# Cutting two large replication loads into twelve small ones that are issued between the unit loads of a selective scan

## The chip, the cores and the metric

One core of a Trainium2 chip runs the whole kernel. The metric is the device time of one execution in microseconds (us). The time of the kernel before is the median of three runs.

## The reference, cut to what matters

The layer works on two images of 512 channels and 64 x 64 positions. It has two parts: a Mamba layer, and a mixture of eight experts with two chosen per token. The change lies in the Mamba layer's scan. For each image (b), each of 1024 inner channels (d), each of 16 states (n), and 4096 positions in order (t):

```
def step(h, inp):
    u_t, d_t, b_t, c_t = inp
    dA = jnp.exp(d_t[..., None] * A)
    dBu = (d_t * u_t)[..., None] * b_t[:, None, :]
    h = dA * h + dBu
    y = jnp.einsum('bdn,bn->bd', h, c_t)
    return (h, y)
...
y = y + u * D_skip
y = y * jax.nn.silu(z)
out = y @ out_proj_w.T
```

The rows b_t and c_t (B and C below) depend on the image and the position and are the same for all 1024 channels. The result is added to the input, and the experts work on the sum.

## The kernel before, in words

The program has four stages with a barrier between them. Stage A makes u, z and the 64 rows `xdbl` (32 rows for delta, 16 of B, 16 of C) and writes them to HBM. Stage B is the scan with the output projection. Stage C sorts the tokens to experts, and stage D is the experts. Only SyncE's queue (SP) of stage B is changed, with one waiting count on GpSimd (POOL) and one on VectorE (DVE).

**Groups, units, slots.** Stage B takes 256 positions of one image at a time; that is a group, (q, b) with q from 0 to 15 and b 0 or 1, so 32 groups, g = 2q + b. A group has eight units c = 0 to 7, one for each 128 channels, and a unit has two slots of eight states each, s = 2c + h. The code of every engine is one fixed order over these slots.

- DVE in each slot: the scan (`tensor_tensor_scan`, L1425) over 8 states x 257 columns, then the input of the next slot (`inputs`, L1410 and L1414, which reads the replicated B). After the scan of slot 2c+1 it first takes du of unit c+1 over to PSUM (`move_du`, L1399), and behind the inputs it gates unit c-2 (`gate`, L1436, which reads z). Statistics of a finished group and the router's logits are put in at a few slots.
- ACT: the exponentials for dA (L859), keeping of the last state (L851), u times D_skip (`skip`, L867), copies.
- POOL: at slot 2c, ahead of its other work, du = delta x u of unit c+1 (`input_u`, L555); in every slot the product with the replicated C (`times_c`, L563). Ten steps of the logarithm for the next group's delta stand at slots 3 to 14 (L571, L578, L583), and the normalisation of the finished group at slots 12 and 13 (L616, L618).
- PE: sums over the states by transposes into PSUM (L1096), the turn back (L1108), the products of the next group's delta (L1080), and at slots 2 to 5 the output product of the group before (L1124, L1129; it adds the residual x1).

**The DMA queue.** SP issues all loads and stores of stage B in one written order, and waits in that order:

- `load_unit(q, b, c)`: u and z of a unit, 128 KB each, into one of four buffers (`RING = 4`). It waits until unit c-4 is gated. So unit c is asked for when slot 2c-3 of DVE ends, and DVE wants its du behind the scan of slot 2c-1.
- `load_bc`: B and C of the next group, each read from HBM once for every one of the 128 partitions: 16 rows of 256 positions x 128 partitions, 2 MB each. There are two buffers of each, for b = 0 and 1.
- `load_dt`: the 32 rows for delta of group g+2. `load_xt`: the residual input of group g-1 into `x1`. `store_group`: the two results of group g-2 (x1 and tn, 512 KB each) to HBM; it waits for POOL's normalisation.

In `group_b` of SP, behind `load_unit` of unit 0 stands `store_group`, behind unit 1 `load_xt`, behind unit 2 `load_dt`, and behind unit 3 `load_bc` whole. The functions that the diff touches:

Of the kernel before, what the change touches and what calls it, by code (L numbers as in the profile page):

```python
# [20 lines left out]
P = 128  # L21
# [3 lines left out]
TC = 256  # L25
# [44 lines left out]
def at_least(eng, sem, value):  # L70

    if isinstance(value, int) and value <= 0:
        return
    eng.wait_ge(sem, value)


def metaformer_layer(nc, x, x_tok, ln_w, ln_b, in_wT, conv_w, conv_b, xp_wT, dt_wT, dt_b, A_log, D_skip,
# [5 lines left out]
    CI = DI // P  # L83
    NTAP = conv_w.shape[1] // CI
    HALO = NTAP - 1
    NS = A_log.shape[1] // CI
    R = dt_wT.shape[0]
    XD = xp_wT.shape[1]
    NE, _, HID = w1.shape
    HM = HID // P  # L90
    CAP = int(CAPACITY_FACTOR * T / NE)
# [11 lines left out]
    xdbl_d = nc.dram_tensor("xdbl_d", [XD, T], F32).ap()  # L103
    tn_d = nc.dram_tensor("tn_d", [T, DIM], F32).ap()

    with ExitStack() as ctx:
        sems = {}

        def sem(name):
            if name not in sems:  # L110
                sems[name] = ctx.enter_context(nc.semaphore(name))
            return sems[name]
# [23 lines left out]

        in_w, in_w_r = arena.take_both(KD * 2 * DI, "p (k m) -> p k m", k=KD)
        _, in_hi_r = arena.take_both(KD * 2 * DI, "p (k m) -> p k m", k=KD)
        xp_w = arena.take(CI * XD).rearrange("p (c m) -> p c m", c=CI)
        cw = arena.take(CI * NTAP)  # L140
# [15 lines left out]
        def tok(q, b):  # L156

            return bass.ds(q * TC + b * L, TC)
# [49 lines left out]

        PE_DT = (0, 1, 6, 7)
        PE_OUT = (2, 4)
        PE_TR = (8, 10)
# [15 lines left out]
        def before(q, b):  # L229
            return (q, 0) if b else (q - 1, 1)  # L230

        def after(q, b):
            return (q + 1, 0) if b else (q, 1)

        def first_pair(q):
            return isinstance(q, int) and q == 0

        def last_pair(q):
            return isinstance(q, int) and q == STEPS - 1

        def seg(t):
            return t.rearrange("p (n t) -> p n t", n=HN)

        arena.back_to(LASTING)
        _, w1_hi_r = arena.take_both(KD * HID, "p (k m) -> p k m", k=KD)
        w1_lo, w1_lo_r = arena.take_both(KD * HID, "p (k m) -> p k m", k=KD)
        _, w2_hi_r = arena.take_both(HM * DIM, "p (h m) -> p h m", h=HM)
# [102 lines left out]
        def _(sp):  # L352
# [61 lines left out]
            def load_dt(q, b):  # L414

                at_least(sp, sem("B_dt_multiplied"), 4 * (2 * q + b - 1))
                sp.dma_start(dtT[b][0:R, :], xdbl_d[0:R, tok(q, b)]).then_inc(sem(f"B_dt_loaded{b}"), 16)

            def load_bc(q, b):

                n = NB * CI * q + CI * b
                at_least(sp, sem("B_scanned"), 2 * (n - CI))
                at_least(sp, sem("B_c_multiplied"), 2 * (n - CI))
                for rep, r0 in ((Brep, R), (Crep, R + NS)):
                    src = xdbl_d[r0:r0 + NS, tok(q, b)].rearrange("(a n) t -> a n t", a=1)
                    sp.dma_start(rep[b], src.broadcast_to([P, NS, TC])).then_inc(sem(f"B_bc_loaded{b}"), 16)

            def load_unit(q, b, c):
                n = NB * CI * q + CI * b + c
                at_least(sp, sem("B_gated"), n - RING + 1)  # L430
                r = c % RING
                for t, d in ((u_t, u_d), (z_t, z_d)):
                    sp.dma_start(t[r], d[c * P:(c + 1) * P, tok(q, b)]).then_inc(sem(f"B_uz_loaded{r}"), 16)  # L433
# [5 lines left out]
            def store_group(q, b):  # L439
                g = 2 * q + b  # L440
                sp.wait_ge(sem("B_normed"), TT * (g + 1))
                for t, d in ((x1, out), (tn, tn_d)):
                    sp.dma_start(d[tile_rows(q, b), :].rearrange("(a p) m -> p a m", p=P), t)\
                        .then_inc(sem("B_tokens_stored"), 16)

            def load_xt(q, b):

                at_least(sp, sem("B_tokens_stored"), 32 * (2 * q + b))
                sp.dma_start(x1, x_tok[tile_rows(q, b), :].rearrange("(a p) m -> p a m", p=P))\
                    .then_inc(sem("B_xt_loaded"), 16)  # L450

            def group_b(q, b, first, last):
                for c in range(CI):
                    load_unit(q, b, c)
                    if c == 0 and not first_pair(q):
                        store_group(q - 1, b)
                    if c == 1 and not first:
                        load_xt(*before(q, b))
                    if c == 2 and not last_pair(q):
                        load_dt(q + 1, b)  # L460
                    if c == 3 and not last:
                        load_bc(*after(q, b))

            for b in range(NB):
                load_dt(0, b)
            load_bc(0, 0)
            for b in range(NB):
                group_b(0, b, b == 0, False)
            with sp.Fori(1, STEPS - 1) as q:
# [36 lines left out]
        def _(pool):  # L506
# [50 lines left out]
            def times_c(q, b, c, h):  # L557
                m = 2 * (NB * CI * q + CI * b + c) + h
                if c == 0 and h == 0:
                    pool.wait_ge(sem(f"B_bc_loaded{b}"), 32 * (q + 1))  # L560
                pool.wait_ge(sem("B_state_kept"), m + 1)
                hv = seg(hb[(2 * c + h) % 4])[:, :, 1:SEG]
                pool.tensor_tensor(hv, hv, Crep[b][:, h * HN:(h + 1) * HN, :], ALU.mult)\  # L563
                    .then_inc(sem("B_c_multiplied"), 1)
# [438 lines left out]
        def _(pe):  # L1003
# [65 lines left out]
            def dt_product(q, b, r):  # L1069

                g = 2 * q + b
                if r == 0:
                    pe.wait_ge(sem(f"B_dt_loaded{b}"), 16 * (q + 1))
                else:
                    pe.wait_ge(sem("B_abs"), 4 * g + r)
                if r == 2:
                    at_least(pe, sem("B_x1_copied"), TT * (g - 1))
                for a in range(2):
                    c = 2 * r + a
                    ins = pe.matmul(misc_ps[:, a * TC:(a + 1) * TC],  # L1080
                                    dt_w[:, c * P:(c + 1) * P], dtT[b], start=True, stop=True)
                ins.then_inc(sem("B_dt_multiplied"), 1)

            def sums(q, b, c, h):

                n = NB * CI * q + CI * b + c
                if h == 0:
                    at_least(pe, sem("B_yT_copied"), n)
                    pe.wait_ge(sem("B_skip"), n + 1)
                    for a in range(TT):  # L1090
                        pe.matmul(yT_ps[:, a * P:(a + 1) * P], u_t[c % RING][:, a * P:(a + 1) * P], ident,
                                  start=(a == 0), stop=False, is_transpose=True, skip_group_check=True)
                pe.wait_ge(sem("B_c_multiplied"), 2 * n + h + 1)
                for k in range(HN):
                    for a in range(TT):
                        ins = pe.matmul(yT_ps[:, a * P:(a + 1) * P],  # L1096
                                        seg(hb[(2 * c + h) % 4])[:, k, 1 + a * P:1 + (a + 1) * P], ident,
                                        start=False, stop=(h == 1 and k == HN - 1 and a == TT - 1),
                                        is_transpose=True, skip_group_check=True)
                ins.then_inc(sem("B_summed"), 1)  # L1100
# [48 lines left out]
            def group_b(q, b, first, last):  # L1149
                g = 2 * q + b  # L1150
                for c in range(CI):
                    for h in range(2):
# [8 lines left out]
                        sums(q, b, c, h)  # L1161
                        if not last and s in PE_DT:
                            dt_product(*after(q, b), PE_DT.index(s))
                        if not first:
# [129 lines left out]
        def _(dve):  # L1294
# [107 lines left out]
            def inputs(q, b, c, h):  # L1402

                n = NB * CI * q + CI * b + c
                m = 2 * n + h
                if c == 0 and h == 0:
                    dve.wait_ge(sem(f"B_bc_loaded{b}"), 32 * (q + 1))
                at_least(dve, sem("B_scanned"), m)
                at_least(dve, sem("B_state_kept"), m + 1 - 2 * NB * CI)
                dve.tensor_tensor(dbu[:, :, 0], one.broadcast_to([P, HN]), state[:, b, c, h * HN:(h + 1) * HN],  # L1410
                                  ALU.mult).then_inc(sem("B_carried"), 1)
                if h == 0:
                    dve.wait_ge(sem("B_du_moved"), n + 1)
                dve.tensor_tensor(dbu[:, :, 1:SEG],  # L1414
                                  du_ps.rearrange("p (o t) -> p o t", o=1).broadcast_to([P, HN, TC]),
                                  Brep[b][:, h * HN:(h + 1) * HN, :], ALU.mult).then_inc(sem("B_started"), 1)
# [388 lines left out]
```

## Time and profile before

| what | value |
|---|---|
| median of three runs | 7478.15 us (7474.11 to 7478.18) |
| the profiled execution: its time / its span | 7494.11 us / 7492.4 us |
| DVE busy over the span | 5027.0 us (67%) |
| PE busy over the span | 5247.4 us (70%) |
| ACT and POOL busy over the span | 3641.0 us (49%) and 3589.7 us (48%) |
| stage B | from about 1008 to 5413 us of the span |

Read it in this way: the busy shares are means over four stages, and stage B has its own. A row of waits says which engine stood still before which instruction, what ended the wait, the total, how often, and the longest. In a timeline a row is a start, a duration and an instruction, with the idle time before it in brackets. SPq rows are the issues of DMAs; the duration there is how long SP took to hand the DMA over, not how long the data took.

### The profile page before, as it was taken

How to read it: one execution, taken by the hardware profiler on the slowest of the kernel's cores; microseconds unless marked ns; L12 is line 12 of the kernel's file. 1: busy time of each engine (PE TensorE's matmuls, PEld its weight loads, DVE VectorE, ACT ScalarE, POOL GpSimd, SP SyncE). 2: the span in 40 equal slices, each digit the busy share in tenths (PEclk: the TensorE clock that was granted, in tenths of full speed). 3: DMA queues.
4: the chain of work that ended last, by engine and by line, in shares of the span. 5: the costliest groups of instructions: out<-in, count | busy, mean ns of one | idle time of the engine just before them, and what ended most of it. 6: DMA issues, size and time to landing. Idle time of an engine off the chain costs nothing.

```text
span 7492.4 us, 81074 instructions
## 1 busy us (share of the span) xinstructions
PE 5247.4 (70%) x27178; PEld 4305.7 (57%) x27178; DVE 5027.0 (67%) x4107; ACT 3641.0 (49%) x7638; POOL 3589.7 (48%) x1671
## 2 busy tenths in 40 slices
PE   7999955655655556555555565555529999999999
PEld 5666634444444444444444444444418888988888
DVE  5566648878888788788887887878783333233332
ACT  3333346656666566566665665666402333333332
POOL 1111137767677687676776777768511111111111
PEclk9999967777776777667777776777759999999999
DMA  2222242222322322223223232232101222112220
GB/s 92 87 96 87 86 100 43 64 61 55 65 51 57 67 52 61 57 57 66 48 60 65 55 59 56 57 67 48 67 12 22 70 65 68 45 45 69 70 65 11
DMA packets 380186, 454.70 MB, mean 61 GB/s; under 512 B 25267, under 2 KB 306995, under 8 KB 379410
## 3 DMA queue, kind: packets, MB, share of 16 engines
q1 hardware_dynamic: 359826, 414.82, 22.5%
q0 software_dynamic: 20096, 36.68, 2.7%
q8 instruction: 126, 2.06, 0.1%
q14 instruction: 138, 1.13, 0.1%
HBM read 332.12 MB, written 122.88 MB: 61 GB/s over the span
## 4 chain that ended last, share of the span: by engine, by line
PE 25%; POOL 20%; issue 16%; DVE 12%; DMA 7%; SPq 5%; POOLq 0%; DVEq 0%; ACT 0%; ACTq 0%
POOL buffer L563 11%; DMA buffer<-z_d 7%; DVE banks L1414 5%; SPq L433 5%; PE banks L1269 4%; PE banks L1251 4%; PE banks L1253 4%; PE banks L1271 4%; PE banks L1270 4%; PE banks L1252 4%; DVE buffer L1425 4%; POOL buffer L578 3%; POOL buffer L555 1%; POOL buffer L571 1%; POOL buffer L583 1%
## 5 line engine op out<-in xcount | busy, mean ns | idle before, releaser
L1425 DVE TENSOR_TENSOR_SCAN buffer<-buffer,banks 128x2056 f32<-128x2056 f32 x512 | 2269.0, 4432 | 30.1 <-DVE banks L1414 6.2
L563 POOL TENSOR_TENSOR buffer<-buffer 128x2048 f32<-128x2048 f32 x512 | 2135.9, 4174 | 262.7 <-ACT buffer L851 244.7
L859 ACT ACTIVATE buffer<-buffer 128x256 f32<-128x256 f32 x4096 | 1685.4, 495 | 2.5 <-issue 1.7
L1096 PE MATMUL banks<-buffer 128*128 128x128 f32 x8192 | 1451.7, 353 | 198.4 <-POOL buffer L563 197.7
L1096 PEld LDWEIGHTS banks<-buffer 128*128 128x128 f32 x8192 | 1360.7, 189 | 291.7 <-POOL buffer L563 246.6
L1108 PE MATMUL banks<-buffer 128*128 128x128 f32 x512 | 167.6, 428 | 1632.5 <-DVE buffer L1436 1627.1
L1414 DVE TENSOR_TENSOR banks<-banks,buffer 128x2048 f32<-128x2048 f32 x512 | 1174.8, 2295 | 0.2 <-issue 0.2
L1108 PEld LDWEIGHTS banks<-buffer 128*128 128x128 f32 x512 | 71.3, 195 | 1747.9 <-DVE buffer L1436 1687.9
L708 POOL DMA_INDIRECT out_dram<-buffer x80 | 130.4, 1630 | 1583.5 <-DVE buffer L1730 1212.7
L973 ACT ACTIVATE buffer<-banks,buffer 128x256 f32<-128x256 f32 (+1 forms) x640 | 296.6, 466 | 1197.8 <-PE banks L1253 1197.8
L1251 PE MATMUL banks<-buffer 128*128 128x256 f32 (+1 forms) x2560 | 713.9, 279 | 3.4 <-issue 1.9
L1253 PE MATMUL banks<-buffer 128*128 128x256 f32 (+1 forms) x2560 | 713.4, 279 | 0.0
L1252 PE MATMUL banks<-buffer 128*128 128x256 f32 (+1 forms) x2560 | 712.7, 278 | 0.0
L1706 DVE TENSOR_TENSOR buffer<-buffer 128x512 fp32r<-128x512 f32 (+1 forms) x320 | 215.4, 673 | 654.6 <-ACT buffer L977 654.6
L555 POOL TENSOR_TENSOR buffer<-buffer 128x256 f32<-128x256 f32 x256 | 186.7, 729 | 837.3 <-DMA buffer<-z_d 782.4
L1399 DVE TENSOR_TENSOR banks<-banks,buffer 128x256 f32<-128x256 f32 x256 | 104.8, 409 | 623.7 <-POOL buffer L555 623.7
L1269 PE MATMUL banks<-buffer 128*128 128x512 f32 (+1 forms) x1280 | 508.4, 397 | 0.0
L1271 PE MATMUL banks<-buffer 128*128 128x512 f32 (+1 forms) x1280 | 505.1, 395 | 0.0
L1270 PE MATMUL banks<-buffer 128*128 128x512 f32 (+1 forms) x1280 | 505.0, 395 | 0.0
L1251 PEld LDWEIGHTS banks<-buffer 128*128 128x128 f32 x2560 | 483.8, 189 | 6.1 <-issue 2.1
L1252 PEld LDWEIGHTS banks<-buffer 128*128 128x128 f32 x2560 | 483.8, 189 | 1.8
L1253 PEld LDWEIGHTS banks<-buffer 128*128 128x128 f32 x2560 | 484.5, 189 | 0.0
(199 smaller groups left out, 9003.7 us busy)
## 6 DMA issues: line engine op xcount, KB each, us to landing
buffer<-xdbl_d SPq DMA_DIRECT2D x64, 2048.0 KB, 31.9
buffer<-in_w SPq DMA_DIRECT2D x64, 1024.0 KB, 7.4
z_d<-buffer SPq DMA_DIRECT2D x32, 1024.0 KB, 6.4
u_d<-buffer SPq DMA_DIRECT2D x32, 1024.0 KB, 5.8
buffer<-u_d SPq DMA_DIRECT2D x256, 128.0 KB, 2.1
buffer<-z_d SPq DMA_DIRECT2D x256, 128.0 KB, 2.2
buffer<-in_x SPq DMA_DIRECT2D x32, 512.0 KB, 4.7
buffer<-in_x_tok SPq DMA_DIRECT2D x32, 512.0 KB, 3.9
```

The costliest lines, as they stand in the source:

```text
L433: sp.dma_start(t[r], d[c * P:(c + 1) * P, tok(q, b)]).then_inc(sem(f"B_uz_loaded{r}"), 16)
L563: pool.tensor_tensor(hv, hv, Crep[b][:, h * HN:(h + 1) * HN, :], ALU.mult)\
L859: ins = act.activation(seg(dA[h])[:, n, 1:SEG], delta[b][:, c, :], ACT.Exp, scale=A_neg[:, c * NS + h * HN + n:c * NS + h * HN + n + 1])
L1096: ins = pe.matmul(yT_ps[:, a * P:(a + 1) * P], seg(hb[(2 * c + h) % 4])[:, k, 1 + a * P:1 + (a + 1) * P], ident, start=False, stop=(h == 1 ...
L1251: pe.matmul(o, hi, x_hi_r[xb][:, kk, 0:n], start=(kk == 0), stop=False)
L1252: pe.matmul(o, hi, x_lo_r[xb][:, kk, 0:n], start=False, stop=False)
L1253: ins = pe.matmul(o, lo, x_hi_r[xb][:, kk, 0:n], start=False, stop=(kk == KD - 1))
L1269: pe.matmul(ps, hi, w2_hi_r[:, h, :], start=(h == 0), stop=False)
L1270: pe.matmul(ps, hi, w2_lo_r[:, h, :], start=False, stop=False)
L1271: ins = pe.matmul(ps, lo, w2_hi_r[:, h, :], start=False, stop=(h == HM - 1))
L1414: dve.tensor_tensor(dbu[:, :, 1:SEG], du_ps.rearrange("p (o t) -> p o t", o=1).broadcast_to([P, HN, TC]), Brep[b][:, h * HN:(h + 1) * HN, ...
L1425: dve.tensor_tensor_scan(hb[(2 * c + h) % 4], dA[h], banks[:, 0:HN * SEG], 0.0, ALU.mult, ALU.add)\
```

## The change

`load_bc` gets a third argument, a piece. The 16 states are cut at (0, 3, 6, 9, 12, 14, 16) into six pieces, and piece i of B and of C is issued behind the unit load of c = 2 + i. The waits of `load_bc` are made once, ahead of piece 0. `store_group` moves from behind unit 0 to behind unit 1, `load_xt` from unit 1 to unit 2, `load_dt` from unit 2 to unit 3. The counts on which DVE and POOL wait for B and C are six times as high. At the start all six pieces of group 0 are issued in a row.

```
-            def load_bc(q, b):
+            def load_bc(q, b, piece):
                 n = NB * CI * q + CI * b
-                at_least(sp, sem("B_scanned"), 2 * (n - CI))
-                at_least(sp, sem("B_c_multiplied"), 2 * (n - CI))
+                if piece == 0:
+                    at_least(sp, sem("B_scanned"), 2 * (n - CI))
+                    at_least(sp, sem("B_c_multiplied"), 2 * (n - CI))
+                n0, n1 = BC_EDGES[piece:piece + 2]
                 for rep, r0 in ((Brep, R), (Crep, R + NS)):
-                    src = xdbl_d[r0:r0 + NS, tok(q, b)].rearrange("(a n) t -> a n t", a=1)
-                    sp.dma_start(rep[b], src.broadcast_to([P, NS, TC])).then_inc(sem(f"B_bc_loaded{b}"), 16)
+                    src = xdbl_d[r0 + n0:r0 + n1, tok(q, b)].rearrange("(a n) t -> a n t", a=1)
+                    sp.dma_start(rep[b][:, n0:n1, :], src.broadcast_to([P, n1 - n0, TC]))\
+                        .then_inc(sem(f"B_bc_loaded{b}"), 16)
...
                     load_unit(q, b, c)
-                    if c == 0 and not first_pair(q):
+                    if c == 1 and not first_pair(q):
                         store_group(q - 1, b)
-                    if c == 1 and not first:
+                    if c == 2 and not first:
                         load_xt(*before(q, b))
-                    if c == 2 and not last_pair(q):
+                    if c == 3 and not last_pair(q):
                         load_dt(q + 1, b)
-                    if c == 3 and not last:
-                        load_bc(*after(q, b))
+                    if c >= BC_FIRST and not last:
+                        load_bc(*after(q, b), c - BC_FIRST)
...
-            load_bc(0, 0)
+            for piece in range(BC_PIECES):
+                load_bc(0, 0, piece)
...
-                    pool.wait_ge(sem(f"B_bc_loaded{b}"), 32 * (q + 1))
+                    pool.wait_ge(sem(f"B_bc_loaded{b}"), 32 * BC_PIECES * (q + 1))
...
-                    dve.wait_ge(sem(f"B_bc_loaded{b}"), 32 * (q + 1))
+                    dve.wait_ge(sem(f"B_bc_loaded{b}"), 32 * BC_PIECES * (q + 1))
```

## Rows read from the trace of the kernel before

**Rows 1.** Busy time by engine, most of stage B (us, instructions, granted clock, DMA).

```profile
core 0: us, PE busy (x) PEld busy (x) DVE busy (x) ACT busy (x) POOL busy (x), PEclk, DMA share, GB/s
1188.00:5303.00 4115.00, 2331.53 (x11029) 1878.82 (x11028) 3489.95 (x2123) 2533.66 (x5761) 3034.11 (x1330) 0.72 0.28 58
```

**Rows 2.** What VectorE waited for in the same stretch: total, times, longest.

```profile
DVE banks L1399 <- POOL buffer L555: 568.6, 30, 21.1
DVE buffer L1425 <- DVE banks L1414: 3.8, 17, 0.6
```

**Rows 3.** What GpSimd waited for in the same stretch.

```profile
POOL buffer L555 <- DMA buffer<-z_d: 776.6, 60, 29.0
POOL buffer L563 <- ACT buffer L851: 215.1, 96, 4.4
```

**Rows 4.** Timeline of SyncE's DMA queue, units 1 to 5 of one group.

```profile
1859.46 0.37 SPq L433 DMA_DIRECT2D buffer<-u_d  x1
1859.92 0.38 SPq L433 DMA_DIRECT2D buffer<-z_d  x1
...
1873.80 0.33 SPq L433 DMA_DIRECT2D buffer<-u_d  x1
...
1889.28 5.17 SPq L426 DMA_DIRECT2D buffer<-xdbl_d  x2
1902.48 11.45 SPq L433 DMA_DIRECT2D buffer<-u_d  x1
1914.07 2.07 SPq L433 DMA_DIRECT2D buffer<-z_d  x1
1934.22 0.33 SPq L433 DMA_DIRECT2D buffer<-u_d  x1
```

**Rows 5.** Timeline of VectorE, slots 5 to 8 of that group.

```profile
1901.91 0.41 DVE L1436 TENSOR_TENSOR buffer<-banks,buffer 128x256 f32<-128x256 f32 x1
...
1909.25 4.43 DVE L1425 TENSOR_TENSOR_SCAN buffer<-buffer,banks 128x2056 f32<-128x2056 f32 x1
1930.85 0.43 DVE L1399 TENSOR_TENSOR banks<-banks,buffer 128x256 f32<-128x256 f32 x1 [17.16 <-POOL buffer L555]
```

**Rows 6.** Timeline of GpSimd around that wait.

```profile
1876.46 0.73 POOL L555 TENSOR_TENSOR buffer<-buffer 128x256 f32<-128x256 f32 x1 [1.25 <-DMA buffer<-z_d]
...
1930.00 0.72 POOL L555 TENSOR_TENSOR buffer<-buffer 128x256 f32<-128x256 f32 x1 [25.31 <-DMA buffer<-z_d]
```

**Rows 7.** DMA issues of stage B: count, KB each, median us to landing.

```profile
buffer<-xdbl_d SPq DMA_DIRECT2D x64, 2048.0 KB, 31.9
...
buffer<-u_d SPq DMA_DIRECT2D x256, 128.0 KB, 2.1
buffer<-z_d SPq DMA_DIRECT2D x256, 128.0 KB, 2.2
...
buffer<-in_x_tok SPq DMA_DIRECT2D x32, 512.0 KB, 3.9
...
buffer<-xdbl_d SPq DMA_DIRECT2D x32, 32.0 KB, 1.8
```

**Rows 8.** Busy time in stretches of the same group, columns as in the first group.

```profile
1889.30:1902.50 13.20, 13.20 (x50) 8.44 (x49) 12.99 (x9) 10.11 (x24) 13.20 (x6) 0.82 0.51 109
1902.50:1914.00 11.50, 11.50 (x55) 7.13 (x54) 10.97 (x4) 7.44 (x17) 2.19 (x1) 1.00 0.70 128
...
sum 134.00, PE 74.61 PEld 59.69 DVE 115.01 ACT 83.93 POOL 100.61; mean PE 9.33 PEld 7.46 DVE 14.38 ACT 10.49 POOL 12.58
```

**Rows 9.** Timeline of SyncE's DMA queue, first group.

```profile
1057.35 7.66 SPq L426 DMA_DIRECT2D buffer<-xdbl_d  x2
1109.93 0.34 SPq L433 DMA_DIRECT2D buffer<-u_d  x1
```

**Rows 10.** Timeline of TensorE, output product's last part and turn back, same group.

```profile
1901.85 1.02 PE L1129 MATMUL banks<-buffer 128*128 128x512 f32 x2
1902.71 0.38 PE L1108 MATMUL banks<-buffer 128*128 128x128 f32 x2
```

**Rows 11.** What SyncE's queue waited for, most of stage B.

```profile
SPq L443 <- POOL buffer L618: 206.4, 30, 7.4
```

More of the change, by code:

```diff
@@ L206, in metaformer_layer @@
         misc_ps = bank[7]
+        BC_FIRST = 2
+        BC_EDGES = (0, 3, 6, 9, 12, 14, 16)
+        BC_PIECES = len(BC_EDGES) - 1
         PE_DT = (0, 1, 6, 7)
```

## The prediction

> **What bounds the kernel now.** I read the busy time by stretch first, since the shares of the whole page mix four stages. In the middle 4115 us of stage B, VectorE is busy 3490 us, GpSimd 3034, ScalarE 2534 and TensorE 2332 [rows 1]. So VectorE comes nearest to filling the stage, and still 625 us are missing. The waits of VectorE come next: 568.6 us of the 625 are one wait, 30 times, at the move of du, released by GpSimd's du product [rows 2]. The other named wait is 3.8 us; the last 53 us are short gaps between instructions, some 1.7 us a group. The same view of GpSimd says why du was late: before that product it stood 776.6 us for the z load, 60 times [rows 3]. In one group these are two very different waits, 1.25 us at unit 2 and 25.31 us at unit 4 [rows 6].
>
> The timelines show the place. Unit loads are asked for every 14.35 us (1859.46, 1873.80) while VectorE runs freely. Behind unit 3's load both replication loads go out at 1889.28. Unit 4's u load is issued at 1902.48, and its issue takes 11.45 us; z follows at 1914.07 [rows 4]; GpSimd starts du at 1930.00 [rows 6]. VectorE's scan of slot 7 ended at 1913.7, and du is moved at 1930.85, after 17.16 us of idle time [rows 5]. The data confirm it: from 1889.28 to 1930.0 the queue moved 4.46 MB (two loads of 2048 KB and two of 128 KB) in 40.7 us, 110 GB/s, and the two stretches inside show 109 and 128 GB/s [rows 8]. The unit load stands in line behind 4.19 MB. A control comes free: in the first group both replication loads go out at 1057.35, and no unit load is due until 1109.93 [rows 9]; there the stall is missing (30 stalls, in groups 1 to 30; the last group loads no B and C).
>
> So the sequence is: large load, late z, late du, VectorE idle, once in each of 30 groups, 18.95 us in the mean.
>
> **How much lateness is free.** The issue at 1902.48 would, with no queue, land z 0.43 + 2.2 us later, at about 1905.1 [rows 4, 7], du would take 0.73 us, and VectorE wants it at 1913.7. So a unit load can be late by about 1913.7 - 0.8 - 1905.1 = 7.8 us before VectorE notices. This number decides the rest.
>
> **Part 1, the six pieces.** At 110 GB/s a pair of three states (2 x 384 KB = 0.79 MB) takes 7.2 us, and a pair of two (0.52 MB) 4.8 us. Bytes and row lengths don't change. Behind a unit load (about 3 us from issue to landing of both) the pair is through at 3 + 7.2 = 10.2 us after the unit's issue, and the next unit is asked for at 14.35 us. Then nothing is ahead of it: all 18.95 us of the stall go. The limit for a pair is 14.35 - 3 + 7.8 = 19.1 us, that is 2.7 times my 7.2.
>
> What can a cut load cost that a whole one doesn't? Ten more DMAs per group. The smallest load of the stage, 32 KB, lands in 1.8 us [rows 7], so 1.8 us is the most that a start and a completion can be. If none of it overlapped, a pair would take 7.2 + 2 x 1.8 = 10.8 us, and the queue would be through at 13.8, still before 14.35. The lower end is nothing, and I take that for the time, because both ends are below 19.1 and give the same answer. If the cover were gone, the price would be 10 x 1.8 = 18 us a group, 540 us over 30 groups, nearly the whole gain.
>
> The Trainium skill ("DMA: Bandwidth & Descriptors", sections "Anatomy of one DMA" and "Bandwidth") speaks against the change: it gives each DMA about 2.0 us of fixed cost and advises batches of at least 1 MiB, and here 2 MB become 384 KB. By that page, as an estimate, the twelve pieces of a group would pay 12 x 2.0 = 24 us in place of 4, which is 20 us x 30 = 600 us if it were all exposed, about 7510 us in all. The rows say that it isn't exposed, since VectorE's slack of 7.8 us and the idle queue lie over it; the same page also says that the fixed part overlaps when the load is issued early.
>
> The issue on SP: an issue into a free queue takes 0.33 to 0.38 us, and only behind 4 MB did it take 11.45 [rows 4]. The unit issue at 1902.48 was let through at 1913.93, when 16 us of work (1.8 MB at 110 GB/s) was still ahead; a pair never has more than 0.79 MB outstanding, so I expect no long issue. Ten issues at 0.4 are 4 us a group on an engine that otherwise waits for VectorE.
>
> **Part 2, deadlines of the pieces.** Piece 5 is issued behind unit 7, after the gate of slot 11; the next group's first input stands behind the scan of slot 15, four slots or 28.7 us later. Piece 5 lands some 9 us after its issue at worst. It used to be there much earlier, but 20 us remain. Piece 0 moves ahead by one unit and waits for all products with C of the previous group. It is asked for at 1873.80 in the pattern shown, in slot 1. GpSimd had by then taken up unit 0, as its du for unit 2 starts at 1876.46 [rows 6]. So this wait costs SP about nothing, and if it cost some microseconds only load_dt and piece 0 itself stand near it.
>
> **Part 3, the moved store, residual and delta loads.** The store waited for GpSimd's normalisation 206.4 us in all, 30 times, 7.4 at most [rows 11]. One unit (14.35 us) later the normalisation is at least 6.9 us past, and the wait goes, but VectorE never waited for it: nothing. The store brings 1 MB behind unit 1, by the row of 512 KB in 3.9 us [rows 7] at most 8 us, through before unit 2 is asked for. The residual load now shares unit 2's gap with piece 0: 3 + 3.9 + 7.2 = 14.1 us against 14.35, the tightest gap of all, with 7.8 us behind it; doubling the pair's time there would stall by 14.1 + 7.2 - 14.35 - 7.8 < 0, just not. The residual is asked for at about 1874.5 and lands at about 1879; TensorE uses it at 1901.85 [rows 10]. 22 us remain. The delta load (32 KB) is for the group after next. All nothing.
>
> **Part 4, what becomes late next.** With the stall gone a group lasts 134.0 - 17.2 = 116.8 us, VectorE busy 115.0 of it, GpSimd 100.6, ScalarE 83.9, TensorE 74.6 [rows 8]. The order of slots on GpSimd could still make du late with a mean of 86%. But after each stall GpSimd starts at 1930.00 with two slots of products in arrears, and VectorE never waits for it again in that group (30 waits in 30 groups [rows 2]). Without the stall it has no arrears, so its worst moment is behind us. TensorE is wholly busy from 1889.3 to 1914.0, with the output product, at a granted clock of 0.82 and then 1.00, the 2.4 GHz level [rows 8]. It turns unit 1 back at 1902.71 [rows 10]; the gate of unit 1 would come after slot 7 and the next inputs, some 2.5 us behind 1913.7, at about 1916, 13 us later. It keeps up without using the stall. The clock was not lowered by this load but raised, so I don't expect the denser stage to slow it; if the stretch went from 1.00 to the 1.2 GHz level, its 11.5 us would be 23, still inside 11.5 + 13.
>
> **The sum.** 30 stalls, 568.6 us, nothing added. The profiled execution took 7494.11 us, 0.21% over the median, and becomes 6925.5. Applied to the median: 7478.15 - 568.6 = 6909.6 us, 7.6% less. A group's period falls from 135.9 to about 116.9 us.
>
> **The rivals.**
>
> *The stall goes, but a smaller one comes (GpSimd, or the tight gap of unit 2).* For it: three engines are now above 70% in a group with a fixed order, and the gap of unit 2 has 0.25 us to spare before the slack begins. Against it: the arrears argument and 7.8 us of slack. One to four microseconds a group are 30 to 120 us: 6940 to 7030.
>
> *The pieces run slowly, and one stall becomes several; the time ends above the old one.* All 128 partitions read the same rows of HBM, and now three rows at a time, not 16. If that lowers the rate, each of the six pairs delays the unit behind it. Up to 19.1 us a pair costs nothing. Above that, six stalls of (p - 19.1) us plus 3.9 for the residual reach the old 18.95 at p = 21.6, so at 36 GB/s in place of 110. At 28.8 us a pair (a quarter of the rate) it is 62 us a group, 7478 + 30 x (62 - 19) = 8770. For it: the whole loads already move only 110 GB/s, while the residual's 512 KB in 3.9 us is 134. Against it: a factor of three is needed, and the 128 KB unit loads, with even less data, land in 2.1 us.
>
> *The change doesn't do what it says.* If the stall came from something that the cut keeps, such as SP's slow issue or the fixed cost per DMA in full, the time would stay at 7470 to 7510. Against it stands the first group, where the same loads stall nobody.
>
> **How the numbers follow.** All stalls gone: 0.84 (6895 to 6925, the point 6910). Smaller stall: 0.11. No change: 0.02. Slow pieces above the old time: 0.03. The range 6892 to 6970 takes the first case and the lower half of the second. A change under 0.2% (15 us) is what a measurement can't tell from none. Faster 0.95, same 0.02, slower 0.03.
>
> **What the changed profile would show.** VectorE's wait for du gone or below 1 us a group; z landing in 2 to 3 us at every unit; no u issue above 3 us; pairs through in 7 to 11 us; unit loads every 14.35 us in all of the group; 97% or more of VectorE in stage B; SP no longer waiting at the store. I am wrong if VectorE waits at the input product (B late), at the scan (sums late), or at du again for unit 3.

## The result and the profile after

The changed kernel takes 6918.24 us, the median of four runs (6913.23 to 6923.51), against 7478.16 us before: a ratio of 0.9251, with a 95% interval of 0.9235 to 0.9267. That is 559.9 us less. Forecast were 6910 us and 568.6 us less, in a range of 6892 to 6970.

What VectorE waits for in stage B, from before its start to after its end (engine, line, what released it: total us, times, longest us):

```profile
DVE banks L1406 <- POOL buffer L562: 55.3, 1, 55.3
DVE buffer L1451 <- ACT buffer L887: 17.8, 2, 9.9
...
DVE buffer L1432 <- DVE banks L1421: 6.2, 29, 0.6
```

The move of du is L1406 now. Against 568.6 us in 30 waits [rows 2] one wait is left, and it is the start of the stage, where the first delta has to be made. It was 55.1 us before, so the change left it alone. Nothing remains of the 30 stalls.

SP's queue in one group of the changed kernel, unit 1 to unit 5:

```profile
1757.46 0.33 SPq L439 DMA_DIRECT2D buffer<-u_d  x1
...
1758.59 0.41 SPq L449 DMA_DIRECT2D out_dram<-buffer  x1
...
1771.82 0.37 SPq L439 DMA_DIRECT2D buffer<-u_d  x1
...
1773.05 0.38 SPq L455 DMA_DIRECT2D buffer<-in_x_tok  x1
1773.75 0.95 SPq L431 DMA_DIRECT2D buffer<-xdbl_d  x2
1786.14 0.35 SPq L439 DMA_DIRECT2D buffer<-u_d  x1
...
1800.49 0.35 SPq L439 DMA_DIRECT2D buffer<-u_d  x1
1800.93 0.38 SPq L439 DMA_DIRECT2D buffer<-z_d  x1
1801.50 0.95 SPq L431 DMA_DIRECT2D buffer<-xdbl_d  x2
1814.84 0.34 SPq L439 DMA_DIRECT2D buffer<-u_d  x1
```

Read the first column. The unit loads are 14.3 us apart in these rows, and the issue behind a pair takes 0.35 us, where the one behind the whole loads took 11.45 [rows 4]. Behind the rows shown two gaps are longer, 14.9 and 15.5 us (the loads of units 6 and 7). The next group's unit 1 is asked for at 1874.14, so the period is 116.7 us, where 116.8 was forecast.

The loads by size (count, KB, median us to landing), to be laid beside [rows 7]:

```profile
buffer<-xdbl_d SPq DMA_DIRECT2D x256, 384.0 KB, 7.0
...
buffer<-xdbl_d SPq DMA_DIRECT2D x128, 256.0 KB, 4.6
buffer<-u_d SPq DMA_DIRECT2D x256, 128.0 KB, 2.1
buffer<-z_d SPq DMA_DIRECT2D x256, 128.0 KB, 2.1
```

Stretches of the changed kernel (us, busy time with instructions of PE, PEld, DVE, ACT, POOL, granted clock, DMA share, GB/s): most of stage B, one period, and the gap behind unit 2, which was called the tightest:

```profile
1200.00:4700.00 3500.00, 2209.58 (x10888) 1785.36 (x10888) 3444.24 (x2100) 2503.31 (x5697) 3011.52 (x1321) 0.76 0.26 68
1743.05:1859.72 116.67, 73.89 (x365) 59.53 (x366) 114.84 (x71) 83.41 (x191) 100.48 (x45) 0.76 0.24 68
1771.82:1786.14 14.32, 8.79 (x45) 7.45 (x46) 14.11 (x9) 9.42 (x22) 7.42 (x4) 0.74 0.48 110
```

VectorE is busy 3444 of 3500 us, 98.4%, where it was 84.8% [rows 1]. GpSimd went from 74 to 86%, with the same work in less time.

### The profile page after: what moved, and what is told of

Same layout as the page of the kernel before. It is cut to its first block, busy times and chain, and to the rows that moved or that the text cites. A ratio compares the mean times of both kernels' runs of the same rounds, so it can differ in the third digit from the quotient of the medians.

```text
span 6911.5 us, 81954 instructions
## 1 busy us (share of the span) xinstructions
PE 5140.1 (74%) x27178; PEld 4223.1 (61%) x27178; DVE 5023.2 (73%) x4107; ACT 3634.7 (53%) x7638; POOL 3594.1 (52%) x1671
## 4 chain that ended last, share of the span: by engine, by line
PE 28%; issue 19%; DVE 18%; POOL 17%; DMA 1%; POOLq 0%; DVEq 0%; SPq 0%; ACT 0%; ACTq 0%
POOL buffer L570 9%; DVE banks L1421 8%; DVE buffer L1432 6%; PE banks L1276 4%; PE banks L1258 4%; PE banks L1277 4%; PE banks L1278 4%; PE banks L1260 4%; PE banks L1259 4%; POOL buffer L585 3%; POOL buffer L562 2%; DMA buffer<-z_d 1%; POOL buffer L578 1%; POOL buffer L590 1%; POOL buffer L623 1%
## 5 line engine op out<-in xcount | busy, mean ns | idle before, releaser
L1103 PE MATMUL banks<-buffer 128*128 128x128 f32 x8192 | 1372.6, 340 | 101.6 <-POOL buffer L570 101.0
L1103 PEld LDWEIGHTS banks<-buffer 128*128 128x128 f32 x8192 | 1296.4, 182 | 176.4 <-POOL buffer L570 121.0
L1115 PE MATMUL banks<-buffer 128*128 128x128 f32 x512 | 161.3, 414 | 1196.3 <-DVE buffer L1443 1191.8
L1115 PEld LDWEIGHTS banks<-buffer 128*128 128x128 f32 x512 | 69.0, 189 | 1314.2 <-DVE buffer L1443 1250.8
L1733 DVE TENSOR_TENSOR buffer<-banks,buffer 128x512 f32<-128x512 f32 x80 | 55.2, 690 | 610.9 <-PE banks L1278 610.9
L1258 PEld LDWEIGHTS banks<-buffer 128*128 128x128 f32 x2560 | 483.7, 189 | 6.5 <-issue 2.6
L1259 PEld LDWEIGHTS banks<-buffer 128*128 128x128 f32 x2560 | 483.7, 189 | 1.7
L1260 PEld LDWEIGHTS banks<-buffer 128*128 128x128 f32 x2560 | 484.4, 189 | 0.0
L531 POOL TENSOR_TENSOR buffer<-buffer 128x1024 f32<-128x1024 f32 x32 | 76.9, 2402 | 767.3 <-PE banks L1037 329.4
```

Of the source, the lines that this page charges most:

```text
L1103: ins = pe.matmul(yT_ps[:, a * P:(a + 1) * P], seg(hb[(2 * c + h) % 4])[:, k, 1 + a * P:1 + (a + 1) * P], ident, start=False, stop=(h == 1 ...
L1258: pe.matmul(o, hi, x_hi_r[xb][:, kk, 0:n], start=(kk == 0), stop=False)
L1259: pe.matmul(o, hi, x_lo_r[xb][:, kk, 0:n], start=False, stop=False)
L1260: ins = pe.matmul(o, lo, x_hi_r[xb][:, kk, 0:n], start=False, stop=(kk == KD - 1))
```

## The experiments

Each kernel was timed beside the kernel before on the same chip; ratios are to that, with their 95% intervals. Stall totals leave out the one wait at the start of the stage.

**The cut without the moves.** The three conditions of the moved loads are set back:

```
-                    if c == 1 and not first_pair(q):
+                    if c == 0 and not first_pair(q):
                         store_group(q - 1, b)
-                    if c == 2 and not first:
+                    if c == 1 and not first:
                         load_xt(*before(q, b))
-                    if c == 3 and not last_pair(q):
+                    if c == 2 and not last_pair(q):
                         load_dt(q + 1, b)
```

> The six pieces, but store, residual and delta loads stand at their old units 0, 1 and 2. Theory (the cut alone removes the stall): 6900 to 6930 us, the same as the changed kernel within 0.3%; VectorE's 30 waits for du gone; SP waits at the store again by about 200 us in all, 30 times, and nobody waits for SP. Rival (the moves matter, because a unit load behind a store that waits is late): VectorE's wait for du at unit 1 of each group, 1 to 5 us x 30, 6940 to 7060 us.

6912.64 us, ratio 0.9228 (0.9213 to 0.9244). VectorE never waits for du. SP stands at the store again:

```profile
SPq L439 <- DVE buffer L1443: 2772.8, 241, 13.6
SPq L449 <- POOL buffer L625: 204.2, 30, 7.4
```

These 204 us cost nothing: the queue that stands there has nothing urgent behind the store. To place this kernel beside the changed one on one chip, both were run again.

> The changed kernel itself, to stand on the same chip beside the run without reloads and the run with the cut alone: 6910 to 6925 us.

> The cut alone again, beside the changed kernel. Theory: within 0.1% of it (7 us), since VectorE waited for du in neither. Rival (the moves bring or cost something once the pieces are small): a difference above 0.2% (15 us).

The changed kernel took 6916.05 us and the cut alone 6918.89, ratios 0.9251 (0.9239 to 0.9264) and 0.9253 (0.9240 to 0.9265). Their intervals cover each other, so the moves are worth nothing that can be measured.

**The moves without the cut.** The same three conditions moved in the kernel before, with the two whole loads behind unit 3.

> The whole 2 MB loads stay behind unit 3; store, residual and delta loads are one unit later as in the changed kernel. Theory: no gain, 7470 to 7490 us, 30 stalls of VectorE of 19 us, as before. Rival (the moves bring part of the 560 us): below 7450 us.

7505.21 us beside 7490.49 for the kernel before, ratio 1.0019 (1.0009 to 1.0029). That is outside the expectation, on the slow side. The stall had grown instead of staying:

```profile
DVE banks L1399 <- POOL buffer L555: 588.4, 30, 21.9
```

The delta load now went out right ahead of B and C, at 2435.30 against 2435.96, so it stood in the same line. I put it back to unit 2 and left the other two moved:

```
-                    if c == 3 and not last_pair(q):
+                    if c == 2 and not last_pair(q):
                         load_dt(q + 1, b)
```

> The run with the moves alone, but the delta load stands at unit 2 again, no longer right ahead of the whole B and C loads behind unit 3. Theory (the 32 KB delta load stood in line ahead of B and C and put the end of the line off by 0.66 us a group, 588.4 in place of 568.6 us of stall): the stall is 566 to 572 us again and the time equals the kernel before within 0.1%. Rival (the moved store or residual load made those 15 us): the stall stays at 585 us or more, the time 0.2% above the kernel before.

7477.34 us, ratio 1.0002 (0.9993 to 1.0011). Its row:

```profile
DVE banks L1399 <- POOL buffer L555: 553.7, 30, 21.0
```

The time went back to that of the kernel before, as the theory of the line had it, but the stall came out smaller than expected, 553.7 against 566 to 572. The moved store and residual load are ruled out: they are moved here too, and cost nothing that can be measured. That the place of the delta load cost the 0.2% is likely but not shown beyond noise, since the two intervals touch (1.0009 to 1.0029, and 0.9993 to 1.0011). The stalls can't settle it, because they vary from one execution to the next. Span less stall is 6923.8 us before (7492.4 - 568.6), 6916.6 with the moves (7505.0 - 588.4) and 6913.2 here (7466.9 - 553.7). The spans of these three executions differ by 38 us, and by 11 when the stall is taken off, so the stall is most of the difference.

**Two large pairs, apart and together.** Two pieces of eight states in place of six:

```
-        BC_EDGES = (0, 3, 6, 9, 12, 14, 16)
+        BC_EDGES = (0, 8, 16)
+        BC_UNITS = (3, 5)
...
-                    if c >= BC_FIRST and not last:
-                        load_bc(*after(q, b), c - BC_FIRST)
+                    if c in BC_UNITS and not last:
+                        load_bc(*after(q, b), BC_UNITS.index(c))
```

and in the second run `BC_UNITS = (3, 4)`.

> Two pairs of eight states (1 MB for B, 1 MB for C) behind units 3 and 5. Theory of the slack (3 us for the unit loads + 19.05 us for the pair at 110 GB/s, against 14.35 us to the next unit + 7.8 us of free lateness): 22.05 against 22.15, stalls of 0 to 1 us, so 6905 to 6950 us. Rival (only loads that are through before the next unit is asked for are hidden, no slack): each pair stalls by 7.7 us, 15.4 us a group, 7370 us.

> The same two pairs of eight states behind units 3 and 4. Theory of one queue with a backlog: by unit 5 the queue has 3 + 19.05 + 2.4 + 19.05 = 43.5 us of work in a time of 28.7 + 7.8 = 36.5 us, a stall of 7.0 us a group in all, 7120 us (7080 to 7160). Rival (only the size of one load counts, not what stood in the queue before): as two apart, 6905 to 6950 us.

Apart: 6976.48 us, ratio 0.9317 (0.9301 to 0.9332), above the expected 6905 to 6950. This is the row for the middle of the stage, all 30 groups with a load:

```profile
DVE banks L1407 <- POOL buffer L563: 57.0, 30, 3.4
```

Together: 7073.26 us, ratio 0.9445 (0.9429 to 0.9460), 7 us below the expected 7080 to 7160, and in the whole stage, start included:

```profile
DVE banks L1407 <- POOL buffer L563: 207.4, 31, 54.9
```

Two pairs apart stall by 1.9 us a group, not by the 7.7 or 15.4 of a kernel without slack, and not by the 0 to 1 of the theory either. All 30 stalls stand at unit 4, behind the first pair, and none behind the second. In one group the first pair goes out at 2509.62 and the second at 2539.11. These are stretches of that group, two behind the first pair and one behind the second (columns as above):

```profile
2509.62:2522.30 12.68, 11.56 (x49) 6.86 (x48) 12.47 (x9) 9.64 (x23) 12.68 (x6) 0.96 0.52 92
2522.30:2534.00 11.70, 11.66 (x54) 6.96 (x52) 10.87 (x4) 7.53 (x18) 2.14 (x1) 1.00 0.54 112
2539.10:2553.00 13.90, 8.41 (x42) 7.09 (x40) 13.69 (x9) 9.94 (x23) 13.74 (x6) 0.75 0.74 151
```

The first 2 MB moved at 92 to 112 GB/s, the second, as large, at 151. From the first issue to the last landing a pair takes 24.1 us behind unit 3 and 17.9 behind unit 5, in the mean of 29 groups. I had put 19.05 us for each. Why the place counts is open. TensorE is busy for 91 and 100% of the first two stretches and 61% of the third, but the small pairs of the changed kernel take 8.0 us behind unit 3 and behind unit 5 alike.

Two pairs together stall by (207.4 - 54.9) / 30 = 5.1 us a group, where the sum said 7.0. That the time came near is in part luck, because the stall isn't where the sum had put it. One group:

```profile
2546.00 1.01 SPq L432 DMA_DIRECT2D buffer<-xdbl_d  x2
2558.69 0.35 SPq L440 DMA_DIRECT2D buffer<-u_d  x1
...
2561.72 5.03 SPq L432 DMA_DIRECT2D buffer<-xdbl_d  x2
...
2573.75 0.43 DVE L1407 TENSOR_TENSOR banks<-banks,buffer 128x256 f32<-128x256 f32 x1 [3.98 <-POOL buffer L563]
```

The wait at 2573.75 is for du of unit 4. The sum had it at unit 5, behind both pairs, and there no group has one. Up to the z load of unit 4 both kernels issue the same, and yet z lands 15.3 us after unit 4's u issue with a second pair behind it and 12.1 without (means of 29 groups). So data that stand behind a load can slow it too, if a line is already ahead of it; how is open. The rival that only the size of a load counts is out, since the sizes were the same and the time differs by 97 us.

**The same pairs ahead of z.** Two runs keep sizes, counts and units, and put the pair between a unit's own u and z load: with two pairs of eight states, and with the six small pairs.

```
                 for t, d in ((u_t, u_d), (z_t, z_d)):
+                    if t is z_t and ahead is not None:
+                        load_bc(*ahead)
                     sp.dma_start(t[r], d[c * P:(c + 1) * P, tok(q, b)]).then_inc(sem(f"B_uz_loaded{r}"), 16)
```

> The two pairs of eight states of the run with two pairs apart, at the same units 3 and 5, but issued between that unit's u and z load. Sizes, counts and bytes are the same, only the order against one z load differs. Theory: z is late by 19 us twice a group, less 6.3 to 7.8 us of free lateness: 11.3 to 12.8 us x 2 x 30 on top of 6910, so 7590 to 7680 us, slower than the kernel before. Rival (the size of the loads decides): about 6976 us, as two pairs apart.

> The changed kernel, but each pair of pieces is issued between the unit's own u and z load, so z always has its pair ahead of it (7.2 us for three states, 4.8 for two) where it had a free queue. Theory: lateness 7.2 to 7.8 us against 7.8 us of free lateness by my reading, or some 6.3 by what two pairs apart showed: 0 to 1.5 us at four units of a group, 6905 to 7090 us. Rival (small pieces never matter wherever they stand): 6905 to 6930 us, z landing in 9 to 10 us and no wait of VectorE.

One thing is needed to read them. GpSimd's du product takes u and not z, but one semaphore counts both loads of a unit, and du waits for the full count. That is why a late z holds up du, though u is there.

Two large pairs ahead of z: 7599.25 us, ratio 1.0144 (1.0127 to 1.0161), the only cut kernel slower than the uncut one. Its row for the whole stage:

```profile
DVE banks L1407 <- POOL buffer L563: 724.9, 62, 55.1
```

Without the start these are 669.8 us in 61 waits, 11.0 us each, and the two places differ here too: 14.3 us at unit 3 and 7.9 at unit 5, in the mean.

Six small pairs ahead of z: 6971.83 us, ratio 0.9306 (0.9291 to 0.9322). GpSimd and VectorE in this run:

```profile
POOL buffer L562 <- DMA buffer<-z_d: 518.7, 118, 10.4
...
DVE banks L1406 <- POOL buffer L562: 53.9, 32, 2.9
```

GpSimd waits 519 us for z and VectorE only 54: the slack swallows nine tenths of it. The stalls are at unit 2 and not at four units as expected, 1.8 us each: there z lands 12.0 us after the u issue, and 9.2 to 9.3 at units 3 to 5 with as much data ahead. Behind the z load of unit 2, and only there, stands the residual load of 512 KB, which reads as a second case of a load in line being slowed by what follows it. Both runs differ from their partner only in the order against one load of a unit.

**More and smaller DMAs.** Every piece is issued state by state, 32 DMAs of 128 KB a group:

```
-                    src = xdbl_d[r0 + n0:r0 + n1, tok(q, b)].rearrange("(a n) t -> a n t", a=1)
-                    sp.dma_start(rep[b][:, n0:n1, :], src.broadcast_to([P, n1 - n0, TC]))\
-                        .then_inc(sem(f"B_bc_loaded{b}"), 16)
+                    for i in range(n0, n1):
+                        src = xdbl_d[r0 + i:r0 + i + 1, tok(q, b)].rearrange("(a n) t -> a n t", a=1)
+                        sp.dma_start(rep[b][:, i:i + 1, :], src.broadcast_to([P, 1, TC]))\
+                            .then_inc(sem(f"B_bc_loaded{b}"), 16)
```

(and 32 * NS in the two waiting counts)

> The changed kernel, but every piece is cut further into one DMA for each state: 32 DMAs of 128 KB a group in place of 12, the same bytes behind the same units. Theory (what a DMA costs to start and complete overlaps with the next one's data): 6905 to 6930 us, unit loads still land in 2 to 3 us. Rival (1.8 us for each DMA, one after the other): a pair of pieces takes 7.2 + 6 x 1.8 = 18 us, with the residual load at unit 2 it exceeds the free time, and VectorE stalls by some 3 us or more a group: 7000 us or more.

6918.96 us, ratio 0.9236 (0.9221 to 0.9251), the same as the changed kernel; VectorE has no wait for du. Unit loads land as before:

```profile
buffer<-u_d SPq DMA_DIRECT2D x256, 128.0 KB, 2.1
buffer<-z_d SPq DMA_DIRECT2D x256, 128.0 KB, 2.1
```

Twenty more DMAs a group leave no trace in the time. They leave a small one in the queue: behind units 3 to 5 a pair of three states takes 8.0 us from first issue to last landing as two DMAs and 8.8 to 9.1 as six, so 0.2 to 0.3 us for each further DMA and not the rival's 1.8.

**Whole loads from another engine's queue.** The kernel before, with `load_bc` taken out of SP and called at slot 6 in ScalarE's program:

```
+                for rep, r0 in ((Brep, R), (Crep, R + NS)):
+                    src = xdbl_d[r0:r0 + NS, tok(q, b)].rearrange("(a n) t -> a n t", a=1)
+                    act.dma_start(rep[b], src.broadcast_to([P, NS, TC])).then_inc(sem(f"B_bc_loaded{b}"), 16)
...
+                        if s == ACT_BC and not last:
+                            load_bc(*after(q, b))
```

> The kernel before with its two whole 2 MB loads, issued by ScalarE at slot 6 in place of SP behind unit 3; nothing is cut and nothing else moves. Theory (the z load waits because it stands behind the bytes in one queue): from another queue it takes turns with them, lands within 3 to 6 us, and the stall goes: 6900 to 6960 us, plus what ScalarE loses by issuing. Rival (the DMA engines are simply full for 38 us, whoever asks): z lands as late as before, 7470 to 7490 us.

7207.75 us, ratio 0.9627 (0.9610 to 0.9644): neither. Half of the gain is there, 282 us beside 7489.75 for the kernel before. The issues on both queues, and GpSimd and VectorE behind them:

```profile
1966.61 4.91 ACTq L898 DMA_DIRECT2D buffer<-xdbl_d  x2
...
1976.88 0.33 SPq L434 DMA_DIRECT2D buffer<-u_d  x1
1977.30 2.50 SPq L434 DMA_DIRECT2D buffer<-z_d  x1
...
1996.42 0.72 POOL L554 TENSOR_TENSOR buffer<-buffer 128x256 f32<-128x256 f32 x1 [13.84 <-DMA buffer<-z_d]
...
1997.27 0.43 DVE L1408 TENSOR_TENSOR banks<-banks,buffer 128x256 f32<-128x256 f32 x1 [9.19 <-POOL buffer L554]
```

Nothing stands ahead of u and z in SP's queue, and still z arrives 19 us after it was asked for, where it takes 2.2 alone. The profile counts packets by queue in a stretch (packets, MB, share of the engines' time). q10 is ScalarE's queue and q1 is SP's; first come the 13.1 us from the u issue on, then the next 6.4:

```profile
q10 hardware_dynamic: 1258, 1.28, 65.0%
...
q10 hardware_dynamic: 744, 0.75, 53.4%
q1 hardware_dynamic: 288, 0.26, 15.7%
```

So u and z did not trickle in beside the bulk. For 13 us none of their packets moved while 1.28 MB of the other queue did, and then all 0.26 MB of them came within 6 us, beside 0.75 MB. It is the same in the 31 groups with such a load: the first packet of unit 4's u moves 9 to 13 us after its issue. What holds it back is open. ScalarE paid too, 4.91 us for the issues.

**What the loads still cost.** The changed kernel without any load of B and C after the first two groups:

```
-                    if c >= BC_FIRST and not last:
+                    if c >= BC_FIRST and not last and first_pair(q) and b == 0:
                         load_bc(*after(q, b), c - BC_FIRST)
...
-                    dve.wait_ge(sem(f"B_bc_loaded{b}"), 32 * BC_PIECES * (q + 1))
+                    dve.wait_ge(sem(f"B_bc_loaded{b}"), 32 * BC_PIECES)
```

(the same in GpSimd's wait)

> The changed kernel without any replication load after those of the first two groups: all later groups use the B and C of the first two, so this part of the computation is left out. It asks what the 30 x 4 MB still cost. Theory (nothing, all twelve pieces are hidden and VectorE alone sets stage B): within 0.2% of the changed kernel beside it, 6905 to 6930 us. Rival (traffic slows VectorE, GpSimd or ScalarE, or small waits are left): more than 15 us below it.

Part of the computation is left out here, so only the time counts. 6922.15 us, ratio 0.9255 (0.9243 to 0.9268), beside 0.9251 for the changed kernel on the same chip. Most of its stage B:

```profile
1200.00:4700.00 3500.00, 2210.93 (x10900) 1786.53 (x10899) 3444.68 (x2099) 2505.66 (x5698) 3011.37 (x1320) 0.76 0.10 32
```

Traffic is 32 GB/s in place of 68, and every engine's busy time and number of instructions are the same within 0.15%. From VectorE's first scan of the stage to its last it is 3723.4 us without the loads and 3723.5 in the changed kernel. The 126 MB are hidden.

## Why the prediction was right

*The bound.* One wait, 30 times, 568.6 us: right. All 30 went: from VectorE's first scan of the stage to its last it is 571.9 us less than before (4295.4 against 3723.5). The run without reloads shows that no part of B and C is left in the time.

*The cause.* The z load stood in line behind 4.19 MB. This was argued from one timeline and the first group; now it is shown from three sides. The cut alone brings everything, the moves alone bring nothing, and pairs of one size at the same units give 6976 or 7599 us, by whether they stand behind z or ahead of it.

*The free lateness of 7.8 us.* Right: 7.5 to 7.6 at units 2 to 4, and 8.2 at unit 5. With no data ahead z lands 2.6 us after its unit's u issue, and what is above that is lateness. Laid beside the stall, both in us as means of 29 groups:

| kernel | unit | z landed | late by | stall | free |
|---|---|---|---|---|---|
| before | 4 | 29.2 | 26.6 | 19.0 | 7.6 |
| two pairs apart | 4 | 12.1 | 9.5 | 1.9 | 7.6 |
| two pairs together | 4 | 15.3 | 12.7 | 5.2 | 7.5 |
| two pairs ahead of z | 3 | 24.5 | 21.9 | 14.3 | 7.6 |
| two pairs ahead of z | 5 | 18.7 | 16.1 | 7.9 | 8.2 |
| small pairs ahead of z | 2 | 12.0 | 9.4 | 1.8 | 7.6 |

*The rate of 110 GB/s.* Right as a mean of the stretch it was read from, and not a constant: 92 to 151 GB/s in one group of two pairs apart. The sum for two pairs was 1 to 2 us a group too small by it. A pair of three states took 8.0 us to its last landing where 7.2 was forecast; the forecast had 12 us of room and wasn't touched by it.

*The fixed cost per DMA, 0 to 1.8 us.* The lower end held: 12 and 32 DMAs a group take the same time, and a further DMA keeps the queue 0.2 to 0.3 us longer. The prediction's estimate of 7510 us, from 2.0 us per DMA, did not come. The Trainium skill ("DMA: Bandwidth & Descriptors", section "Anatomy of one DMA") fits that figure to DMAs issued from GpSimd, and these are SP's. The advice of the Trainium skill ("DMA: Bandwidth & Descriptors", section "Rules for kernel authors") to take 1 MiB or more per DMA for bandwidth did not apply, since bandwidth was not what was short: 128 KB replication loads cost no more here than 384 KB ones, and the 2 MB ones cost 560 us by where they stood.

*The moved loads at nothing.* Right in the changed kernel. The delta load was costed at nothing because it is for a later group. That holds with small pieces behind it. Ahead of whole loads it is the likely cause of 0.2%. I had looked at its own deadline and not at what stood behind it in the line.

*What becomes late next.* Nothing. GpSimd at 86% never held VectorE up, and with the stall gone it waits for ScalarE instead, which is slack:

```profile
POOL buffer L570 <- ACT buffer L858: 375.4, 206, 4.3
POOL buffer L562 <- DMA buffer<-z_d: 85.2, 73, 2.7
```

It was 215.1 and 776.6 us [rows 3]. The waits for z that are left are not the pieces' doing. Without any load of B and C the row is the same, because GpSimd is ready for du of units 2 and 5 before their loads have come:

```profile
POOL buffer L562 <- DMA buffer<-z_d: 77.3, 71, 2.5
```

The tightest gap held too: behind unit 2 the next z lands 2.6 us after its u issue, as with nothing ahead. TensorE's granted clock in stage B went from 0.72 to 0.76, so the denser stage didn't slow it.

*The sum.* 568.6 us were forecast, 559.9 measured between medians. Between the profiled executions it was 580.9 (7494.11 - 6913.23). Of these, 7.9 us lie ahead of VectorE's first scan of stage B, which starts at 1067.1 us before and at 1059.2 after. In other executions of kernels with small pieces it starts at 1059 to 1069, so this is no part of the change. The first scan to the last gives 571.9, which is the stall and 3.3 us more. The forecast took a stall that was read in one execution, 16 us above the median, off the median of others. How long the stalls of the median execution were is not on record, so it is likely but not shown that the 8.7 us come from there. Left in its own execution, the stall gives 7494.11 - 568.6 = 6925.5, 7.3 us above what was measured. That the point came within 9 us is in part luck, since single executions of the kernel before already lie 20 us apart (7474.11 to 7494.11).

*The rivals.* A smaller stall by GpSimd or at unit 2 didn't come. The pieces did not run slower: 384 KB land in 7.0 us. That the change does nothing was out by the first group already.

## What to carry to other kernels

In one DMA queue the cost of a transfer is what stands behind it: find the load with the nearest deadline, measure how late it may be (here 7.6 us), and let no more bytes go ahead of it than fit in that and the gap before it. Take the rate from the same stretch of the group, since the same 2 MB took 24.1 us at one place and 17.9 at another. Cutting the bulk and spreading it over the gaps cost nothing, even at 128 KB apiece. One place earlier, ahead of z, the small pairs cost 53 us (6971.83 against 6918.96) and two large ones 623 (7599.25 against 6976.48). A stall of an engine with regular work shows the free lateness directly, as the time from the normal arrival to the end of its last ready instruction.

## What the runs showed of the hardware that was not expected

Another engine's queue is not a way past a bulk transfer. With the 4 MB on ScalarE's queue, u and z on an otherwise empty queue still took 19 us in place of 2.2, and the kernel got 282 us, where the small pieces in one queue got 571 on the same chip (7489.75 against 6918.96). Most of the 19 us are 13 us in which no packet of the urgent load moved at all. The Trainium skill ("DMA: Bandwidth & Descriptors", section "Queues, rings and completion order") says that each DMA engine takes turns between the queues it has work for, a packet at a time. The last 6 us of the trace go with that, 0.26 MB beside 0.75, but the first 13 do not show any turn, and no run here shows why.

In one queue, a load that already has data ahead is slowed by what is issued behind it as well: by 3.2 us with a 2 MB pair behind (15.3 against 12.1), and, it seems, by 2.7 with 512 KB behind (12.0 at unit 2 against 9.3 at units 3 to 5, so the place differs as well). With nothing ahead, z lands 2.5 to 2.8 us after the u issue in the mean, whatever follows (the changed kernel, all eight units).
